# Lookups by one-hot products: the low one-hot made by ScalarE in two steps in place of one comparison on VectorE

**Profile.** One profiled execution on the slowest core, in us unless ns is written; L12 is line 12 of the kernel. 1 busy time (PEld: TensorE's weight loads), 2 busy tenths in 40 slices (PEclk: granted clock), 3 DMA queues, 4 the chain that ended last, 5 costly groups with the idle time before them and its releaser, 6 DMA issues. The chain is left out here.

```text
span 3810.7 us, 54055 instructions
## 1 busy us (share of the span) xinstructions
PE 2180.7 (57%) x13884; PEld 1780.5 (47%) x13884; DVE 2601.2 (68%) x6924; ACT 945.5 (25%) x2445; POOL 2221.5 (58%) x2151
## 2 busy tenths in 40 slices
PE   5720566650004611844357655655556689999987
PEld 5510566540004510534356554555555456666665
DVE  2973888999467954487745545645455778888886
ACT  2100010000000000100446452000001367777764
POOL 0877577778316745026377772777772455666562
PEclk7555555775557855565677777877777899999997
DMA  3000233210102311026244442533331587778771
GB/s 125 10 7 22 91 102 98 63 44 3 51 20 56 65 30 43 7 74 197 56 106 106 106 106 73 162 105 105 105 105 50 184 265 240 244 241 245 241 231 35
DMA packets 298157, 401.67 MB, mean 105 GB/s; under 512 B 121253, under 2 KB 218125, under 8 KB 296461
## 3 DMA queue, kind: packets, MB, share of 16 engines
q1 hardware_dynamic: 208152, 219.12, 18.9%
q0 software_dynamic: 87456, 170.60, 16.7%
q10 hardware_dynamic: 2373, 10.00, 0.7%
HBM read 369.49 MB, written 35.15 MB: 106 GB/s over the span
## 5 line engine op out<-in xcount | busy, mean ns | idle before, releaser
L1594 DVE TENSOR_TENSOR acc<-acc,ps 128x256 f32 x832 | 350.7, 421 | 443.1 <-PE ps L1638 437.1
L1856 POOL DMA_INDIRECT G<-XLD,src_t_sb x400 | 405.0, 1012 | 269.6 <-PE ps L2166 175.9
L763 POOL DMA_INDIRECT RECD<-REC,rank_c x416 | 457.8, 1100 | 149.4 <-issue 126.6
L1501 POOL DMA_INDIRECT a_G<-H2D,src_t_sb x416 | 403.0, 969 | 187.2 <-issue 126.1
L1501 POOL DMA_INDIRECT a_G<-WHD,dsts_t x352 | 336.3, 955 | 163.3 <-issue 103.3
L1638 PE MATMUL ps<-a_OH,a_G 128*128 128x128 f32 x1664 | 302.5, 366 | 207.2 <-DMA a_G<-H2D,src_t_sb 199.8
L1638 PEld LDWEIGHTS ps<-a_OH,a_G 128*128 128x128 f32 x1664 | 293.3, 278 | 216.6 <-issue 208.7
L1638 PE MATMUL ps<-HT,a_G 128*128 128x128 f32 x1408 | 250.3, 357 | 160.8 <-ACT a_G L1538 158.0
L1638 PEld LDWEIGHTS ps<-HT,a_G 128*128 128x128 f32 x1408 | 239.4, 267 | 171.7 <-issue 158.7
L2162 PE MATMUL ps<-HT,G 128*128 128x128 f32 x1664 | 280.9, 292 | 0.9 <-DVE acc L2075 0.9
L861 PE MATMUL ps<-win_d,X 128*128 128x25 f32 x832 | 187.6, 389 | 138.5 <-DVE X L813 138.5
(11 more groups left out here) (444 smaller groups left out, 5044.1 us busy)
## 6 DMA issues: line engine op xcount, KB each, us to landing
f_XR<-XRD SPq DMA_DIRECT2D x416, 192.0 KB
f_rowb<-LRD SPq DMA_DIRECT2D x104, 256.0 KB, 4.3
sc_lka_picked<-in_src_row_dram SPq DMA_DIRECT2D x26, 512.0 KB
X<-in_src_row_dram SPq DMA_DIRECT2D x26, 512.0 KB
e_lk_row<-DLOW SPq DMA_DIRECT2D x52, 256.0 KB
sc_lka_row<-SLOW SPq DMA_DIRECT2D x34, 256.0 KB, 3.3
lk_row<-SLOW SPq DMA_DIRECT2D x30, 256.0 KB
RECD<-REC,rank_c POOLq DMA_INDIRECT x416, 2.2
```

The lines of the kernel that those rows point to most:

```text
L763: e.indirect_dma_start(out=g.RECD[:, :], out_offset=IOA(ap=g.rank_c[:, j:j + 1], axis=0), in_=REC[:, j, :], in_offset=None).then_inc(lande ...
L1501: e.indirect_dma_start(out=G[:, s, i, :], out_offset=None, in_=table, in_offset=IOA(ap=index[:, t:t + 1], axis=0))\
L1594: e.tensor_tensor(w, w, g.ps[i % BANKS][:, 0:D].rearrange("p (h n) -> p h n", h=2), ALU.add).then_inc(added, 1)
L1856: e.indirect_dma_start(out=G[:, t % RING, :], out_offset=None, in_=g.XLD[:, :], in_offset=IOA(ap=g.src_t[:, t:t + 1], axis=0))\
```

**Timings so far.**

- median of 3 runs: 3810.66 us (3809.2 to 3810.92)
- the profiled execution's own time: 3812.38 us
- its span: 3810.7 us
- TensorE busy (matmul / weight load): 2180.7 us (57%) / 1780.5 us (47%)
- VectorE busy: 2601.2 us (68%)
- ScalarE busy: 945.5 us (25%)
- GpSimd busy: 2221.5 us (58%)
- mean granted TensorE clock: 0.716 of full speed

**Task.**

```python
# layer 0 (8 heads)
e = attn_src[src] + attn_dst[dst] + attn_edge
e = leaky(e)
a_dst = jnp.clip(_seg_softmax(e, dst, N_NODES), 1e-09)
a_src = jnp.clip(_seg_softmax(e, src, N_NODES), 1e-09)
a = jnp.sqrt(a_dst * a_src)
msg_sum = jax.ops.segment_sum(feat_src_fc[src] * a, dst, num_segments=N_NODES)
...
# layer 1 (2 heads)
e = jax.nn.leaky_relu(s[src] + t[dst], negative_slope=0.2)
m = jax.ops.segment_max(e, src, num_segments=N)
ex = jnp.exp(e - m[src])
```

**Change tried.**

`make_hot` is taken out of VectorE's program. ScalarE makes the low one-hot in two activations over the slot's 1024 elements, |p - row| and then relu(1 - that), in place in the bf16 tile, with a semaphore (`near`) between them. `hot_ready`, which TensorE and the row loads wait for, is raised by the second. ScalarE's loop is called at the place in its program that matches the lookup; its other work in these stages stands before or behind it.

```diff
@@ class Lookup
+        self.row_in, self.near, self.hot_ready, self.high_ready, self.looked, self.masked, self.read = (
+            [g.sem(f"{name}_{x}{s}") for s in range(2)]
+            for x in ("row_in", "near", "hot", "high", "looked", "masked", "read"))
@@ def vector(self, e, g, high, out):
-        def make_hot(k, s):
-            e.wait_ge(self.row_in[s], k * 16 + 16)
-            e.wait_ge(self.looked[s], k + 1)
-            e.tensor_scalar(self.hot[:, s, :], self.row[:, s, :], g.iota_p[:, 0:1], None, ALU.is_equal)\
-                .then_inc(self.hot_ready[s], 1)
...
             ins.then_inc(self.masked[s], 1)
-            if more:
-                make_hot(k + 1, s)
             e.wait_ge(self.masked[s], k * 2 + (2 if s else 1))
...
         for s in range(2):
-            make_hot(0, s)
             make_high(0, s)
...
+    def scalar(self, e, g):
+
+        with e.Fori(0, self.turns) as k:
+            for s in range(2):
+                e.wait_ge(self.row_in[s], k * 16 + 16)
+                e.wait_ge(self.looked[s], k + 1)
+                e.activation(self.hot[:, s, :], self.row[:, s, :], ACT.Abs, scale=-1.0, bias=g.iota_p[:, 0:1])\
+                    .then_inc(self.near[s], 1)
+                e.wait_ge(self.near[s], k + 1)
+                e.activation(self.hot[:, s, :], self.hot[:, s, :], ACT.Relu, scale=-1.0, bias=g.ones[:, 0:1])\
+                    .then_inc(self.hot_ready[s], 1)
@@ stage_scatter, scalar, behind the loop of copies
+                look.scalar(e, g)
@@ stage_messages0, scalar, first
+                look_x.scalar(e, g)
+                look.scalar(e, g)
```

More of the change, by code:

```diff
@@ L434, in __init__ @@
         self.split = g.sem(name + "_split")
-        self.row_in, self.hot_ready, self.high_ready, self.looked, self.masked, self.read = (
-            [g.sem(f"{name}_{x}{s}") for s in range(2)] for x in ("row_in", "hot", "high", "looked", "masked", "read"))
+        self.row_in, self.near, self.hot_ready, self.high_ready, self.looked, self.masked, self.read = (
+            [g.sem(f"{name}_{x}{s}") for s in range(2)]
+            for x in ("row_in", "near", "hot", "high", "looked", "masked", "read"))
     def load_rows(self, e, digits):
```

**Estimate beforehand.** GpSimd was taken to bound layer 0's lookup stages and a ring through the row load layer 1's. Turns +38 us, serial start +3 us, less 1 us gave +40 us: 3850 us, range 3834 to 3860.

**After the run.** The edit cost 1.0% of the run time.

The kernel after took 3854.6 us (3849.99 to 3857.95, 6 runs) against 3814.4 us before in the same comparison. The ratio is 1.0103, 95% interval 1.0092 to 1.0114, so the change costs 39 us. The prediction was 3850 us, range 3834 to 3860; it was worked out as 40 us over the 3810.66 us of the first measurement, and the kernel before measured 3.7 us more beside the kernel after.

What follows compares the result with a forecast made beforehand.

Steps and rivals of the forecast that it cites:

- the three loops of layer 0: Scatter and message-stage lookups: VectorE is saturated, but GpSimd ends these stages later, so fewer comparisons only lengthen idles; gain 0.
- The 1 to 2 us that GpSimd might give: Layer 0's lookup stages: a possible gain of 1 to 2 us if GpSimd issues slightly faster; 1 us was counted.
- taking the comparisons off VectorE: Layer 0's three lookup loops: 76 comparisons at 0.47 us each, 36 us at most, taken from VectorE but hidden by idles.
- a ring through the row load: Layer 1's edge lookup: row tile landed, one-hot made, next load issued sets the end; 4.77 us a turn, growing 1.8.
- two ScalarE steps: Layer 1's one-hot on ScalarE: about 1.1 us a step at 1024 elements, two with the wait about 2.3 us.
- faster landings: Layer 1's row loads: less overlap of two slots' loads returns part of the 1.8 us growth, leaving 1.5 us net.
- The net growth of a turn: Layer 1's lookup loop: each turn grows 1.5 us net, 25 turns, 38 us in all.
- the serial start: Added once to the growth of layer 1's turns: 3 us.
- The strongest way to the other side: Row loads limited by shared bandwidth land faster after later release: 3808 us; chances faster by over 0.2% 0.03, within 0.2% 0.04.

**Why the prediction was right.**

The main cause, shown: in layer 1's edge lookup the next row load waited for the finished one-hot, so a one-hot that takes 2.33 us on ScalarE in place of 0.49 us on VectorE lengthened the ring that paced the loop. A turn of two slots went from 4.68 to 6.13 us, 36.9 us over 25.5 turns, of the 39 us that the kernel lost (ratio 1.0103). With a second pair of row tiles and the same ScalarE steps the kernel took 0.9989 of the time before.

- That the three loops of layer 0 (the scatter's and the two of the message stage) bring nothing, because GpSimd's scatter and gathers end later than they do: right. With ScalarE making the one-hots there alone the ratio was 1.0002 (0.9991 to 1.0013). In the kernel after VectorE still stood 55.33 us and 28.47 us behind them (51.76 and 28.59 before). The 1 to 2 us that GpSimd might give did not come: its 416 scatter issues took from 407.5 to 991.8 us, against 406.9 to 990.3.
- That taking the comparisons off VectorE would save it 0.47 us for each of 76 slots there: mis-sized, and without effect only because it was hidden. From the first sum to the last, the scatter's loop shrank from 145.5 to 141.2 us and the message stage's two loops from 47.6 to 47.0 and from 126.0 to 123.6 us: 7.3 us over 73 slots, 0.10 us each. The last part tells why.
- That layer 1's loop is a ring through the row load, and that its end is the stage's, as GpSimd's gathers there end sooner: right. The last gather was issued at 1799.1 us, the last sum started at 1809.4 us. With VectorE making the one-hot but the load issued 1.25 us later, the kernel took 1.0048 of the time before; with the load released by ScalarE's first step, 1.0053 in place of 1.0103; with two row tiles a slot and VectorE's one-hot, 0.9915.
- That two ScalarE steps take 2.3 us: right in size; a step measured 1.15 us and the pair 2.33. But the working that is given does not lead there: the line through 0.71 us at 512 elements and 0.90 us at 832 gives 1.01 us at 1024, hence 2.0 us for two and about +33 us in all, still inside the range. The row at 832 is an exp without a bias operand, the one at 512 takes its bias from a tile, as the two new steps do. The trace of the kernel before has a row of that second form at 128 elements, 389 ns (the mean behind the bar):

```profile
L1910 ACT ACTIVATE HT<-iota_row,lrel_d 128x128 f32<-128x128 f32 x416 | 141.5, 389 | 0.0
```

  The line through it and the 712 ns at 512 gives an estimate of 1.14 us at 1024, which is what was measured. The Trainium skill gives, for an activation with a pointer bias, 280 ns and 0.833 ns an element (ScalarE: Activation LUTs, What ACT_TABLE_LOAD costs), an estimate of 1133 ns for 1024 elements; the trace agrees, with 1132 to 1149 ns. No table load came with the two steps: ScalarE's groups show the same loads, 1.3 us each, in both kernels.
- That faster landings give back 0.3 us a turn: nearly right. The turn less its one-hot is 4.68 - 0.49 = 4.19 us before and 6.13 - 2.33 = 3.80 us after, 0.39 us back, and the time from a load's issue to its use fell from 4.02 to 3.66 us. That it fell because the two slots' loads overlap less fits the runs, where it goes down as the turn gets longer (3.95 us with the load released by the first step, at a turn of 5.25; 3.76 us with VectorE's one-hot and the late release, at 5.64), but no run tests the cause by itself. The net growth of a turn was 1.45 us where 1.5 was forecast. The turn before had been divided by 25 in place of 25.5 (4.77 for 4.68); the growth of a turn, and so the sum, does not hang on it.
- That the serial start costs 3 us: too much. 0.2 us came between the stage's first row load and the first one-hot, and 1.0 us at the end, behind the last one-hot.
- The strongest way to the other side, loads limited by a shared bandwidth that catch up after a later release: wrong as a limit. The row loads' queue went from 37.2% to 50.9% of the 16 DMA engines, and the turn from 4.68 to 3.32 us, when a second row tile let them start earlier. Of the 1.84 us by which the one-hot grew, the loads made up 0.39.

The sum was +40 us and the outcome +39. The turns are nearly all of it, and they were forecast for the right reason (36.9 us for 38). That the rest came so close is luck: the start was put nearly 2 us too high, while the 1 us from GpSimd did not come and 1.0 us of delay was there before the stage began, which the prediction had not counted and which the comparison does not resolve.

**What to carry to other kernels.**

Before work is moved to an idle engine, ask what its last semaphore releases. The one-hot that takes 1.84 us longer cost nothing measurable in layer 0's loops, where GpSimd ends the stage, and 1.45 us a turn where it stood in a ring with a load. Release an input tile at the instruction that reads it last (here worth half of the loss), or give the ring a second tile (worth all of it, and 0.85% below the kernel before when VectorE keeps the comparison). And relieving a saturated engine is worth something only in a stage that it ends. When an instruction's time is taken from rows of other sizes, take rows of the same form.

**What the runs showed of the hardware.**

A comparison of 0.47 us taken from a saturated VectorE shortened a slot by 0.10 us, the mean over 73 slots of layer 0's loops. The timelines of the message stage's loop show it, before (first fence) and after (second): start, duration, and idle before.

```profile
1281.91 2.00 DVE L483 TENSOR_TENSOR lk_picked<-ps,lk_high 128x400 f32<-128x400 f32 x4
...
1283.84 0.47 DVE L466 TENSOR_SCALAR lk_hot<-lk_row,iota_p 128x1024 bf16<-128x1024 bf16 x1
1284.23 1.80 DVE L489 TENSOR_REDUCE T<-lk_picked 128x1600 f32 x1
...
1286.23 2.00 DVE L483 TENSOR_TENSOR lk_picked<-ps,lk_high 128x400 f32<-128x400 f32 x4
...
1288.16 0.56 DVE L466 TENSOR_SCALAR lk_hot<-lk_row,iota_p 128x1024 bf16<-128x1024 bf16 x1
1288.64 1.80 DVE L489 TENSOR_REDUCE T<-lk_picked 128x1600 f32 x1
```

```profile
1284.06 2.01 DVE L478 TENSOR_TENSOR lk_picked<-ps,lk_high 128x400 f32<-128x400 f32 x4
...
1286.32 1.82 DVE L482 TENSOR_REDUCE T<-lk_picked 128x1600 f32 x1 [0.25 <-DVE lk_picked L478]
```

Before, the comparison starts 0.07 us ahead of the end of the masking products, and the sum 0.08 us ahead of the comparison's end: from the products' end to the sum 0.32 us pass (1283.91 to 1284.23). After, the sum has to wait for the products' semaphore, and 0.25 us pass. So in this slot the comparison cost VectorE 0.07 us; the rest it spent in a wait that exists anyway. In the next slot it took 0.56 us in place of 0.47, and 0.41 us pass (1288.23 to 1288.64), so there it cost 0.16 us. The wait is the same in layer 1 of the kernel after, 12.9 us over its 52 sums.

The Trainium skill compares eight chained copies with a semaphore after each and with one behind the last alone, and finds that "the semaphore costs nothing extra here" (VectorE: DVE Perf Modes, The DRAIN you can't avoid). This trace shows another case, in which it does cost: a sum that waits for the product just ahead of it stands idle for 0.25 us, where an operation that waits for nothing new starts 0.07 us before that product's end.
